# Attention values multiplied for two steps at a time, with a fourth probability buffer

**Trace summary.** How to read it: one execution, slowest core, us unless ns; L and a number is a source line. 1 busy time by engine, 2 the same in 40 slices (tenths; PEclk the granted TensorE clock), 3 DMA queues, 4 the chain that set the end, 5 groups by cost and what they waited for, 6 DMA issues and landing times.

```text
span 932.7 us, 19507 instructions
## 1 busy us (share of the span) xinstructions
PE 831.4 (89%) x6346; PEld 496.7 (53%) x6346; DVE 635.1 (68%) x1601; ACT 494.2 (53%) x990; POOL 221.9 (24%) x243
## 2 busy tenths in 40 slices
PE   4989897989799998978599999999988788999994
PEld 2665575655477765545344444444344545777653
DVE  6788888777434445775688888888756765444465
ACT  5645545563255543544277677777755652555331
POOL 2211121155200017610052211122111563000273
PEclk9999999999999999969999999999999999999997
DMA  9399200022134423425500110011000122344243
GB/s 343 130 407 394 88 13 1 6 70 74 58 103 125 125 81 91 147 69 136 136 21 19 39 38 19 19 36 37 1 1 1 47 91 80 114 125 125 76 124 119
DMA packets 56301, 86.95 MB, mean 93 GB/s; under 512 B 7908, under 2 KB 44900, under 8 KB 56036
## 3 DMA queue, kind: packets, MB, share of 16 engines
q1 hardware_dynamic: 49648, 68.96, 22.7%
q0 software_dynamic: 6144, 16.79, 5.8%
q10 hardware_dynamic: 432, 0.17, 0.1%
HBM read 41.00 MB, written 45.35 MB: 93 GB/s over the span
## 4 chain that ended last, share of the span: by engine, by line
PE 64%; DVE 22%; ACT 6%; issue 4%; DMA 2%; POOL 1%; SPq 0%; ACTq 0%; DVEq 0%
PE mid L681 8%; PE ybank L1594 7%; PE mid L625 7%; PE mid L1506 6%; PE ybank L703 5%; PE ybank L642 5%; PE low L1559 5%; PE low L671 3%; PE ybank L1559 2%; PE ybank L584 2%; DVE x L1213 2%; PE mid L568 2%; PE mid L692 2%; DVE mxs L1518 2%; PE ybank L1411 1%
## 5 line engine op out<-in xcount | busy, mean ns | idle before, releaser
L1518 DVE TENSOR_REDUCE mxs<-mid 128x1 f32<-128x512 f32 (+3 forms) x384 | 187.5, 549 | 37.0 <-PE mid L1509 30.0
L1572 ACT ACTIVATE shared<-low 128x512 f32<-128x512 f32 (+2 forms) x192 | 91.2, 505 | 54.1 <-PE low L1559 53.2
L1224 DVE SCALAR_TENSOR_TENSOR shared<-mid,shared 128x176 f32<-128x176 f32 x78 | 26.6, 342 | 93.1 <-ACT shared L886 93.1
L642 PE MATMUL ybank<-wh,shared 128*128 128x256 f16 (+1 forms) x384 | 77.1, 288 | 14.3 <-DVE shared L1178 12.0
L681 PE MATMUL mid<-wh,shared 128*128 x312 | 85.1, 320 | 0.0
L1257 POOL DMA_INDIRECT shared<-scratch_outputs,shared x32 | 31.3, 979 | 214.1 <-DMA scratch_outputs<-hT 205.0
L869 ACT ACTIVATE shared<-mid 128x512 f32<-128x512 f32 (+1 forms) x48 | 28.6, 595 | 97.5 <-PE mid L625 97.4
L882 ACT COPY shared<-low 128x512 f16<-128x512 f16 x78 | 45.6, 585 | 58.2 <-PE low L671 58.0
L1187 DVE SCALAR_TENSOR_TENSOR shared<-mid,shared 128x512 f32<-128x512 f32 (+1 forms) x48 | 33.2, 691 | 63.5 <-PE mid L625 42.5
L854 ACT ACTIVATE hT<-mid,small 128x512 f16<-128x512 f32 x64 | 43.2, 686 | 46.8 <-PE mid L568 46.6
L584 PE MATMUL ybank<-wh,hT 128*128 128x256 f16 x256 | 59.6, 275 | 6.7 <-DVE x L1167 6.6
(11 more groups left out here) (322 smaller groups left out, 2068.0 us busy)
## 6 DMA issues: line engine op xcount, KB each, us to landing
scratch_tokens<-shared SPq DMA_DIRECT2D x34, 512.0 KB, 7.4
stage<-in_w SPq DMA_DIRECT2D x20, 535.5 KB, 7.1
hT<-scratch_tokens SPq DMA_DIRECT2D x78, 128.0 KB, 2.1
scratch_outputs<-hT SPq DMA_DIRECT2D x78, 128.0 KB, 2.0
scratch_operands<-hT SPq DMA_DIRECT2D x48, 128.0 KB, 1.8
shared<-scratch_operands SPq DMA_DIRECT2D x16, 208.0 KB
x<-in_x SPq DMA_DIRECT2D x4, 512.0 KB, 9.2
out_x<-x SPq DMA_DIRECT2D x4, 512.0 KB, 3.3
```

The costliest lines, as they stand in the source:

```text
L642: last = nc.tensor.matmul(ybank[:, t // 2, (t % 2) * D:(t % 2 + 1) * D], us[r_, q % 3, t * P:(t + 1) * P], ws[r_, O_SP + c * D:O_SP + (c + ...
L1518: nc.vector.tensor_reduce(mxs[:, at:at + 1], src[:, 0:keys_of(v)], AX.X, ALU.max).then_inc(mx_done, 1)
L1572: nc.scalar.activation(prob_t[s % 3][:, j, c0:512], s_bank[e % 3][:, c0:512], ACT.Exp, scale=1 / SS).then_inc(exp_done, 1)
```

**Old kernel.**

- median of three runs: 937.88 us (935.86 to 939.58)
- the profiled execution's own time: 934.43 us
- span of the profiled execution: 932.7 us
- TensorE matmuls busy: 831.4 us, 89%
- VectorE busy: 635.1 us, 68%
- ScalarE busy: 494.2 us, 53%
- value products (L1594), first to last: 472.3 to 710.5 us

**Computes.**

```python
def _L1_attn_ref(x, Wq, bq, Wk, bk, Wv, bv, Wo, bo):
    # E = 256, H = 16 heads of D = 16; B = 2, S = 1024
    q, k, v = proj(Wq, bq), proj(Wk, bk), proj(Wv, bv)      # B, H, S, D
    scores = jnp.einsum('bhqd,bhkd->bhqk', q, k) / math.sqrt(D)
    scores = jnp.where(causal[None, None], -jnp.inf, scores)
    scores = scores + _alibi_bias(S)[None]
    probs = jax.nn.softmax(scores, axis=-1)
    out = jnp.einsum('bhqk,bhkd->bhqd', probs, v)
    out = out.transpose(0, 2, 1, 3).reshape(B, S, E)
    return out @ Wo.T + bo
```

**Patch.** The values of steps s - 3 and s - 2 are now both multiplied at the end of each odd step s from 3 on, where before those of step s - 2 were multiplied at the end of each step s from 2 on; the last two steps of a unit are both multiplied in step 1 of the next unit. For this there are four probability buffers instead of three. The fourth lies in the columns of the high weights that held `aTh` and `aTl`; the rows of the first two groups of the output projection, which fall into the last unit, move to the feed-forward network's row buffers `nh` and `nl` (both groups in the same ones, so the second waits for the projection of the first), and the last two groups use the columns of `wh`.

```diff
-            wl[:, 0:2 * MROW].bitcast(F32).rearrange("p (j c) -> p j c", j=QH)]
+            v[:, 0:2 * MROW].bitcast(F32).rearrange("p (j c) -> p j c", j=QH) for v in (wl, wh)]
...
-        aTh, aTl = aT[0:2], aT[2:4]
+        early = [v[:].rearrange("p t d -> p (t d)").rearrange("p (k c) -> p k c", k=KD) for v in (nh, nl)]
+        aTh, aTl = [early[0]] * 2 + aT[0:2], [early[1]] * 2 + aT[2:4]
...
-                nc.scalar.activation(prob_t[s % 3][:, j, c0:512], s_bank[e % 3][:, c0:512], ACT.Exp,
+                nc.scalar.activation(prob_t[s % 4][:, j, c0:512], s_bank[e % 3][:, c0:512], ACT.Exp,
...
-            block_ = prob_t[s % 3][:, :, c0:c0 + P]
+            block_ = prob_t[s % 4][:, :, c0:c0 + P]
...
-                                        prob_t[s % 3][:, j, c0:512], start=(kt == 0), stop=(kt == 4 * qc + 3),
+                                        prob_t[s % 4][:, j, c0:512], start=(kt == 0), stop=(kt == 4 * qc + 3),
...
-            act.wait_ge(pv_done, NS * u + (HALF, NS)[i] + 3)
+            act.wait_ge(pv_done, NS * u + (HALF, NS)[i] + 4)
...
-                if s < 2 and prev:
-                    pe_values(pe, u - 1, 1 - par, NS - 2 + s)
+                if s == 1 and prev:
+                    pe_values(pe, u - 1, 1 - par, NS - 2)
+                    pe_values(pe, u - 1, 1 - par, NS - 1)
...
-                if s >= 2:
+                if s >= 3 and s % 2:
+                    pe_values(pe, u, par, s - 3)
                     pe_values(pe, u, par, s - 2)
...
-            h, l = aTh[a % 2], aTl[a % 2]
+            h, l = aTh[a], aTl[a]
...
         def act_att_out(act, a):
             act.wait_ge(ath_ready, a + 1)
-            if a >= 2:
-                act.wait_ge(y_ready, 3 + a)
-            nc.scalar.copy(aTh[a % 2], a_pair[a]).then_inc(aTh_done, 1)
+            nc.scalar.copy(aTh[a], a_pair[a]).then_inc(aTh_done, 1)
 
         def dve_att_out(dve, a):
             dve.wait_ge(ath_ready, a + 1)
-            nc.vector.tensor_copy(aTh[a % 2], a_pair[a]).then_inc(aTh_done, 1)
+            if a:
+                dve.wait_ge(y_ready, 4 + a)
+            nc.vector.tensor_copy(aTh[a], a_pair[a]).then_inc(aTh_done, 1)
 
         def dve_att_low(dve, a):
             dve.wait_ge(aTh_done, a + 1)
-            if a >= 2:
-                dve.wait_ge(y_ready, 3 + a)
-            nc.vector.tensor_tensor(aTl[a % 2], a_pair[a], aTh[a % 2], ALU.subtract).then_inc(aTl_done, 1)
+            nc.vector.tensor_tensor(aTl[a], a_pair[a], aTh[a], ALU.subtract).then_inc(aTl_done, 1)
...
-                            pool.wait_ge(pv_done, NS * u + 3)
+                            pool.wait_ge(pv_done, NS * u + 4)
...
-            pe.sem_inc(pv_done, 3)
+            pe.sem_inc(pv_done, 4)
```

**Forecast.** TensorE was taken to bound the attention units; 47 pairs saving 10.3 us, less 3.5 us of stalls over seven units and 1 us in the last, left 5.8 us saved: 932.0 us, range 926 to 938.

**Effect.** About level: a run takes 0.35% more time than it did.

The changed kernel takes 938.2 us (median of 20 executions) beside 935.68 us for the kernel before: the ratio is 1.0035, with a 95% interval of 1.0019 to 1.0051. By this ratio it is slower by about 3.3 us (the two medians differ by 2.5). The forecast was 5.8 us faster, counted from the 937.88 us of the first three runs.

A forecast was written before the change was run, and what follows sets the result against it.

The forecast's parts named there:

- TensorE sets the pace of a unit: Attention units: TensorE, busy 29.82 of 30 us, sets the pace, so its savings shorten the path if the others keep up.
- A pair saves 0.22 us, six of them 1.32 us a unit: Joined value groups in attention: each pair saves TensorE 0.22 us at boundaries with ordinary matmuls; 47 pairs save 10.3 us.
- VectorE stalls TensorE by 0.3 us a unit: Attention units: pairs hold back maximum blocks behind four banks, so VectorE stalls TensorE about 0.3 us a unit.
- ScalarE costs 0.2 us in narrow steps: Narrow attention steps, where ScalarE must catch up: about 0.2 us lost a unit.
- The last unit costs 1 us: Last attention unit: no maximum blocks to fill in and TensorE already idles, so 1 us is charged.
- The buffers and moved rows cost nothing: Attention rows in other buffers: they change the order of nothing that is late, cost 0.
- The way to slower that the prediction named: Attention pairs starve ScalarE and VectorE; TensorE waits 0.4 us each, 19 us against 10.3 saved: 947 us; slower had chance 0.08.

**Why the prediction was wrong.**

The main cause: multiplying the values of two steps together does save TensorE about 1.0 us in each attention unit, but in the gaps between pairs TensorE produces score blocks faster than VectorE takes their maxima, only four PSUM banks stand between the two (the output transposition of step 6 takes one of them too), and TensorE waits 1.3 us a unit for a bank. With the maxima taken over every fourth key and so made quick (292 instead of 683 ns for a full block) the same change made the unit 0.81 us shorter, 29.86 to 29.05 us; with the full maxima it made it 0.44 us longer, 29.88 to 30.32, and the kernel slower by a factor of 1.0035 (1.0019 to 1.0051).

Point by point, as the prediction put it:

- *TensorE sets the pace of a unit.* Right before the change: with quick maxima and without the pairs, the unit stayed at 29.86 us.
- *A pair saves 0.22 us, six of them 1.32 us a unit.* Nearly right. Four of the six pairs gave 0.22 us. The pair of steps 6 and 7 gave almost nothing, since the group of step 6 had been followed by the transposition of the maxima and had cost only 0.87 us (578.22 to 579.09 us before); in the changed kernel that transposition itself starts 0.31 us after a 512-column matmul (608.40 to 608.71 us), as a value group does, so no boundary went. The pair of steps 8 and 9 gave 0.13, since TensorE waits in step 10 anyway; the sum is 0.64 us in the value groups and 0.40 in the gaps ahead of them, 1.04 instead of 1.32. The Trainium skill, in "TensorEngine Tiling (Array Packing)" under Key Properties, says that changing the tiling mode drains TensorE. The trace agrees: a full value group of four column strips takes 0.98 us when a score follows it and 0.87 when another value group does. (The transposition after which it also takes 0.87 us fills only 16 columns; no run shows in which mode it runs.)
- *VectorE stalls TensorE by 0.3 us a unit.* This is the step that failed: the term was too small by about 1.0 us a unit, which is the whole gain. It was sized from VectorE's busy time, 25.5 us in what should become 28.6, as if its slack could be used at any time. The measured stall is 1.28 us: 1.14 in step 7 (3.12 instead of 1.98 us) and 0.14 in step 9 (1.84 instead of 1.70), both gone when the maxima were made quick. VectorE is not short of time in total (24.3 us busy in 30 after the change), but it works in turns with TensorE: it idles 1.10 us around the pair of full value groups of steps 4 and 5, because four banks do not hold enough work for 1.84 us, and TensorE idles before that, because four banks are full. The single value groups of the kernel before cut both stretches in half, and so paid for themselves: there VectorE waited 0.25 us at the same place, and no matmul of TensorE waited in step 7. The Trainium skill, in "TensorEngine Tiling (Array Packing)" under PSUM Bottleneck, warns that tiling speeds up TensorE but not the reading of PSUM, and that this may become the limit. Here the reading of PSUM did hold TensorE up by 1.28 us a unit, but it was the reading of ordinary score blocks, and it was short of banks in turns and not of time in total.
- *ScalarE costs 0.2 us in narrow steps.* Right: 0.23 us in steps 10 and 11, and it stayed with the quick maxima. In step 11 after the change the first score starts at 613.49 us, behind the exponential that ends at 613.43 and frees its bank.
- *The last unit costs 1 us.* Too much: the distance into it grew by 0.67 us more than that between other units (ScalarE waits 1.73 us during the last pair before it), and it was itself 0.53 us shorter, so about 0.1 us in all.
- *The buffers and moved rows cost nothing.* Right in the attention stage: with them alone the kernel took 1.0001 (0.9987 to 1.0015) of the time before. The 0.4 us outside the span came with them and was not foreseen; it is within that interval.

The sum of one unit is -1.04 + 0.23 + 1.28 = +0.47 us. From unit to unit, the attention stage grew by 0.12 us in the first distance, by 0.44 in each of the next five, by 1.11 in the one into the last unit, and shrank by 0.53 in the last unit: 2.9 us. With 0.4 us outside the span that is the 3.3 us measured. The way to slower that the prediction named (two engines starved by the pairs, TensorE waiting for banks, 947 us) was the right mechanism at a smaller size: TensorE waits for maximum banks at two of the six pairs of a unit, and not 0.4 us at each.

Two more variants bear on the cause, and they agree with it only in part. With the values of steps 4 and 5 alone multiplied singly again, the unit took 29.46 us, 0.4 less than before the change, and step 7 lost its wait. But that kernel's time was not shorter than before the change (a ratio of 0.9996, 0.9976 to 1.0017; in a second set of runs 0.9997): a part went with a lower granted clock (0.95 over 34 us at the end of attention in one profile, 1.00 in the other), and the rest stays open. And with two of the ten blocks moved out of steps 6 and 7, most of the wait there went, and waits came up in steps 1, 5 and 9, at 30.16 us a unit. So the stall was not tied to one crowded place; that it follows the alternation of long and short turns fits these runs, but no run varied the number of banks.

**What to carry to other kernels.**

Joining small pieces of work on the limiting engine to save its change-over also joins the pauses and the bursts that its neighbours see. Before joining them, compare the longer pause and the longer burst with what the buffers hold: four banks of 0.28 to 0.68 us of VectorE work each did not always cover a pause of 1.85 us here, though VectorE's total was more than 5 us below the unit's. A busy share says whether an engine can keep up on average, and the depth of the buffer says whether it can keep up in turn.

**What the runs showed of the hardware.**

A boundary between four-strip value matmuls and ordinary ones costs TensorE about 0.2 us, 0.11 to 0.13 after the group and 0.09 ahead of it; that was expected from the rows. Not expected: short stretches at the lower clock fall in different places from one execution to the next. In two of the eight profiles one lies in the last attention unit, where the granted clock is 0.50, which is 1.2 instead of 2.4 GHz, over 690.5 to 693.5 and over 702.5 to 705.0 us; in the other six the clock is 1.00 throughout that unit. The span goes with the mean clock, by about 0.5 us for each 0.001, and the mean lay between 0.961 and 0.978, which is enough to hide a gain of 2.8 us in a stage of 240.
